# Two half chains per chunk in the mixer of a fused four-layer kernel

### What does this kernel compute?

```python
def body(h, p):
    y = silu(layernorm(h, l1w, l1b))
    y = sconv(y, pr + 1j * pi, lr + 1j * li)   # y convolved along the positions with a decaying, turning exponential
    h = h + y * scl
    y = layernorm(h, l2w, l2b)
    y = silu(einsum('bld,fd->blf', y, w1) + b1_)   # 64 -> 256
    y = einsum('blf,df->bld', y, w2) + b2_         # 256 -> 64
    return (h + y, None)
```

### What was edited?

Each chunk's positions are divided into two halves of 128 positions (times two sequences). Every step of the mixer is now issued twice, for k = 0 and k = 1, on half the columns, and the two halves are put in one after the other at each step, so that they run as two chains. The scans of the second half start from the last column of the first half's; only there the halves depend on each other, and in the carry to the next chunk. The tiles of a chunk are ordered by position, so that tiles 0 and 1 of a chunk are the first half of both sequences. Half 0 has its turn and back columns in bank 5, half 1 in bank 7; the up products of half 0 go to banks 5 and 6, those of half 1 to 6 and 7. The output products no longer use banks 0 and 1, and so no longer wait for a gate product of the feed-forward; they and the transposes that follow take banks 5, 6, 7 and 5. The costs given to the scheduler are written for half-size steps. The number of matrix products is the same but for `up`, which has eight of 128 columns where it had four of 256.

```diff
-CHUNKS = ((0, 1, 4, 5), (2, 3, 6, 7))
+CHUNKS = ((0, 4, 1, 5), (2, 6, 3, 7))
...
+        def xt_bank_free(s, tau):
+            if s == 0:
+                return [("xt_lo", 0, tau - 2)] if tau >= 2 else []
+            if s == 2:
+                return []
+            if tau % TB >= 2:
+                return [("xt_mix", 1, tau - 1)]
+            return [("xt_lo", 2, j) for j in range(TB)] if tau >= TB else [("xt_lo", 0, NT - 2), ("merge", NM - 1), ("lora_x", 1)] if tau == 0 else [("xt_lo", 0, NT - 1)]
...
-                low = "xt_lo" if s != 1 else "xt_mix"
-                put("PE", 1.0, "xt", s, tau, after=(("xn", s, tau), (low, s, tau - (1 if s == 2 else 2)),
-                                                   *((("x_sum", 2, 3), ("xt_lo", 2, 3)) if s == 1 and ch else ())), rank=0)
+                put("PE", 1.0, "xt", s, tau, after=(("xn", s, tau), *xt_bank_free(s, tau)), rank=0)
...
-        def norm(ch, n):
-            source = (("h_zero", ch) if n == 0 else ("h_conv", ch, n - 1) if n % 2 else ("h_mlp", ch, n - 1))
-            put("DVE", 1.4, "h_stats", ch, n, after=(source,), rank=0)
-            put("POOL", 1.0, "h_rstd", ch, n, after=(("h_stats", ch, n),), rank=0)
-            put("DVE", 0.42, "h_centre", ch, n, after=(("h_stats", ch, n),), rank=0)
-            put("DVE", 0.42, "h_norm", ch, n, after=(("h_rstd", ch, n), ("h_centre", ch, n)), rank=0)
-            put("PE", 0.5, "h_turn", ch, n, after=(("h_norm", ch, n),), rank=0)
+        def norm(ch, n, k):
+            source = (("h_zero", ch, k) if n == 0 else ("h_conv", ch, n - 1, k) if n % 2 else ("h_mlp", ch, n - 1, k))
+            put("DVE", 0.85, "h_stats", ch, n, k, after=(source,), rank=0)
+            put("POOL", 1.0, "h_rstd", ch, n, k, after=(("h_stats", ch, n, k),), rank=0)
+            put("DVE", 0.28, "h_centre", ch, n, k, after=(("h_stats", ch, n, k),), rank=0)
+            put("DVE", 0.28, "h_norm", ch, n, k, after=(("h_rstd", ch, n, k), ("h_centre", ch, n, k)), rank=0)
+            put("PE", 0.3, "h_turn", ch, n, k, after=(("h_norm", ch, n, k),), rank=0)
...
+            for k in range(2):
+                put("DVE", 0.3, "h_zero", ch, k, after=[("win", TB * ch + 2 * k + b) for b in range(B)] + [("mixer_in",), ("turns", DEPTH - 1, 1)], rank=0)
...
+                for k in range(2):
+                    norm(ch, n, k)
+                    put("ACT", 0.4, "active", ch, n, k, after=(("h_turn", ch, n, k),), rank=0)
+                    put("DVE", 0.28, "cos_in", ch, n, k, after=(("active", ch, n, k), ("turns", l, 1)), rank=0)
+                    put("POOL", 0.45, "sin_in", ch, n, k, after=(("active", ch, n, k), ("turns", l, 1)), rank=0)
+                    before = [("cos_scan", ch, n, 0), ("sin_scan", ch, n, 0), ("carry", n - 2)] if k else [("carry", n)] if ch else [("decay",)]
+                    put("DVE", 0.45, "cos_scan", ch, n, k, after=[("cos_in", ch, n, k)] + before, rank=0)
+                    put("DVE", 0.45, "sin_scan", ch, n, k, after=(("sin_in", ch, n, k), ("cos_scan", ch, n, k)), rank=0)
+                    put("POOL", 0.45, "cos_out", ch, n, k, after=(("cos_scan", ch, n, k),), rank=0)
+                    put("DVE", 0.28, "sin_out", ch, n, k, after=(("sin_scan", ch, n, k),), rank=0)
+                    put("PE", 0.55, "h_back", ch, n, k, after=(("cos_out", ch, n, k), ("sin_out", ch, n, k), ("scales",)), rank=0)
+                    put("DVE", 0.28, "h_conv", ch, n, k, after=(("h_back", ch, n, k),), rank=0)
...
+                for k in range(2):
+                    norm(ch, n + 1, k)
+                    put("POOL", 0.45, "h_bias", ch, n + 1, k, after=(("h_conv", ch, n, k),))
+                    put("DVE", 0.3, "affine", ch, n + 1, k, after=(("h_turn", ch, n + 1, k),), rank=0)
+                    put("PE", 0.7, "up", ch, n + 1, k, after=(("affine", ch, n + 1, k), *up_bank_free(ch, n + 1, k)), rank=0)
+                    for f in range(2):
+                        put("ACT", 0.45, "gate", ch, n + 1, k, f, after=(("up", ch, n + 1, k),), rank=0)
+                    put("PE", 0.9, "h_down", ch, n + 1, k, after=(("gate", ch, n + 1, k, 1),), rank=0)
+                    put("DVE", 0.28, "h_mlp", ch, n + 1, k, after=(("h_down", ch, n + 1, k), ("h_bias", ch, n + 1, k)), rank=0)
...
-                put("PE", 2.0, "wout", tau, after=(("affine", ch, n),) + ((("full", (1, 3)[ch], 1 - ch, NM - 1),) if tau % TB > 1 else ()), rank=0)
+                put("PE", 1.0, "wout", tau, after=(("affine", ch, n, tau % TB // 2), *wout_bank_free(tau)), rank=0)
...
+        def up_bank_free(ch, n, k):
+            return [("gate", ch, n, 0, 1)] if k else [("gate", ch, n - 2, 1, 1)] if n > 2 else [("h_zero", ch, 1)]
+
+        def wout_bank_free(tau):
+            return {1: [("gate", tau // TB, 2 * DEPTH - 1, 1, 1)], 3: [("xt_lo", 2, tau - 3)]}.get(tau % TB, [])
...
-            return bank[6 if s == 2 else 6 + tau % 2]
+            return wout_bank(tau) if s == 2 else bank[(5, 7)[min(tau % TB, 1)] if s else 6 + tau % 2]
 
         def wout_bank(tau):
-            return bank[(5, 7, 0, 1)[tau % TB]]
+            return bank[(5, 6, 7, 5)[tau % TB]]
+
+        def turn_cols(k):
+            return bank[5 + 2 * k][:, 256 * k:256 * k + P]
+
+        def back_cols(k):
+            return bank[5 + 2 * k][:, 256 * k + P:256 * k + 2 * P]
+
+        def up_cols(k, f):
+            return slice(256 * (1 - k) + f * P, 256 * (1 - k) + f * P + P)
+
+        def steps_of(k):
+            return slice(k * P, (k + 1) * P)
...
+                    nc.gpsimd.tensor_tensor(inv_dev[:, B * i[2]:B * i[2] + B], var_eps[:, B * i[2]:B * i[2] + B], neghalf[:, 0:B], ALU.pow).then_inc(sem("h_rstd"), 1)
...
+                    nc.scalar.activation(g1[:, f, :, steps_of(k)], psum[:, 5 + k:7 + k, up_cols(k, f)], ACT.Silu,
...
+                    for j in range(B * k, B * k + B):
                         ins = nc.vector.bn_stats(mbn[:, j, :], ht[:, j * C:(j + 1) * C])
                     link(ins)
-                    for j in range(4):
+                    for j in range(B * k, B * k + B):
                         ins = nc.vector.bn_aggr(mmv[:, j, :], mbn[:, j, :])
                     link(ins)
-                    nc.vector.tensor_scalar(var_eps[:, :], mmv[:, :, 1], EPS, None, ALU.add).then_inc(sem("h_stats"), 1)
+                    nc.vector.tensor_scalar(var_eps[:, B * k:B * k + B], mmv[:, B * k:B * k + B, 1], EPS, None, ALU.add).then_inc(sem("h_stats"), 1)
                 elif what == "h_centre":
-                    nc.vector.tensor_tensor(hn[:, :].rearrange("p (j c) -> p j c", c=C), ht[:, :].rearrange("p (j c) -> p j c", c=C),
-                                            mmv[:, :, 0:1].to_broadcast([P, 4, C]), ALU.subtract).then_inc(sem("h_centre"), 1)
+                    k = i[2]
+                    nc.vector.tensor_tensor(by_batch(hn, k), by_batch(ht, k), mmv[:, B * k:B * k + B, 0:1].to_broadcast([P, B, C]),
+                                            ALU.subtract).then_inc(sem("h_centre"), 1)
...
+                    after(dve, e, what.replace("scan", "in"), ch, n, k)
+                    if k:
+                        after(dve, e, what, ch, n, 0)
+                    nc.vector.tensor_tensor_scan(scanned[:, steps], pw[:, 3, l:l + 1].to_broadcast([P, P]), turned_in[:, steps],
+                                                 scanned[:, P - 1:P] if k else start[ch], ALU.mult, ALU.add).then_inc(sem(what), 1)
...
-                    for k in range(2):
-                        ins = nc.tensor.transpose(bank[6][:, k * P:(k + 1) * P], hn[:, k * P:(k + 1) * P], ident[:, :])
-                    ins.then_inc(sem("h_turn"), 1)
+                    ch, n, k = i
+                    after(pe, e, "h_norm", ch, n, k)
+                    nc.tensor.transpose(turn_cols(k), hn[:, steps_of(k)], ident[:, :]).then_inc(sem("h_turn"), 1)
...
+                    nc.tensor.matmul(back_cols(k), cos_in[:, steps_of(k)], dscl[:, n // 2, :], start=True, stop=False)
+                    nc.tensor.matmul(back_cols(k), sin_in[:, steps_of(k)], dscl[:, n // 2, :], start=False, stop=True).then_inc(sem("h_back"), 1)
...
-                            ins = nc.tensor.matmul(bank[5 + 2 * b][:, f * HALF:(f + 1) * HALF], w1t[rows, n // 2, f * P:(f + 1) * P], active[rows, :],
-                                                   start=True, stop=True)
+                            ins = nc.tensor.matmul(bank[5 + k + b][:, up_cols(k, f)], w1t[rows, n // 2, f * P:(f + 1) * P],
+                                                   active[rows, steps_of(k)], start=True, stop=True)
...
-                    after(pe, e, "affine", tau // TB, 2 * DEPTH)
-                    if tau % TB > 1:
-                        after(pe, e, "full", *((3, 0) if tau // TB else (1, 1)), NM - 1)
-                    nc.tensor.matmul(wout_bank(tau), active[rows, k * P:(k + 1) * P], wout[rows, :], start=True, stop=False)
+                    after(pe, e, "affine", tau // TB, 2 * DEPTH, k)
```

(2 more changed lines are left out.)

164 lines of the change are left out of this document (68 added, 96 removed).

### What did one profiled run look like?

How to read it: one execution, slowest core, us unless ns; L and a number is a source line. 1 busy time by engine, 2 the same in 40 slices (tenths; PEclk the granted TensorE clock), 3 DMA queues, 4 the chain that set the end, 5 groups by cost and what they waited for, 6 DMA issues and landing times.

```text
span 882.0 us, 12471 instructions
## 1 busy us (share of the span) xinstructions
PE 768.7 (87%) x4387; PEld 560.0 (63%) x4387; DVE 555.0 (63%) x1137; ACT 317.3 (36%) x511; POOL 434.1 (49%) x545
## 2 busy tenths in 40 slices
PE   3799689999999787768998989899699999879995
PEld 3578455555555366556876767676587777568884
DVE  4444276888888359996357586876967455760015
ACT  3011034555555445333323333323353423233420
POOL 3233222345332235365756565747586676565632
PEclk9899867999999779989999899999699999889998
DMA  8001473544552040345683344435144122133301
GB/s 301 0 1 36 132 212 128 190 149 153 158 156 78 1 160 9 121 155 180 197 278 124 123 135 140 128 123 186 47 110 114 48 87 60 36 111 92 85 3 48
DMA packets 56941, 101.34 MB, mean 115 GB/s; under 512 B 13616, under 2 KB 17200, under 8 KB 54704
## 3 DMA queue, kind: packets, MB, share of 16 engines
q1 hardware_dynamic: 54576, 83.78, 30.5%
q0 software_dynamic: 2304, 16.78, 5.3%
HBM read 74.58 MB, written 27.00 MB: 115 GB/s over the span
## 4 chain that ended last, share of the span: by engine, by line
PE 53%; DVE 29%; POOL 7%; issue 5%; ACT 4%; DMA 3%; SPq 0%; DVEq 0%; ACTq 0%; POOLq 0%
PE psum L1421 19%; PE psum L1441 10%; PE psum L1235 7%; DVE negmax L936 5%; PE psum L1342 3%; PE psum L1331 3%; DVE bnst L1004 3%; ACT probs L763 2%; DVE w_hi L949 2%; PE psum L1477 2%; DVE stage_w L1096 2%; DVE hn L1173 1%; DVE x L1017 1%; POOL wd_lo L692 1%; DMA xt_lo<-turned 1%
## 5 line engine op out<-in xcount | busy, mean ns | idle before, releaser
L1421 PE MATMUL psum<-xt_hi,wgu_hi 128*128 128x512 f32 (+1 forms) x352 | 144.9, 412 | 7.3 <-issue 7.3
L692 POOL TENSOR_TENSOR wgu_lo<-raw,wgu_hi 128x512 fp32r<-128x512 f32 (+1 forms) x88 | 119.0, 1358 | 61.7 <-ACT wgu_hi L823 61.5
L1421 PE MATMUL psum<-xt_hi,wgu_lo 128*128 128x512 f32 (+1 forms) x352 | 142.7, 405 | 0.0
L1421 PE MATMUL psum<-xt_lo,wgu_hi 128*128 128x512 f32 (+1 forms) x352 | 142.5, 405 | 0.0
L936 DVE TENSOR_REDUCE negmax<-psum 128x2 f32<-128x1024 f32 (+3 forms) x128 | 104.0, 820 | 33.1 <-PE psum L1290 31.0
L668 POOL TENSOR_SCALAR_AFFINE_SELECT probs<-probs 128x256 f32<-128x256 f32 x128 | 52.3, 409 | 139.4 <-ACT probs L763 139.4
L763 ACT ACTIVATE probs<-psum 128x1024 f32<-128x1024 f32 (+3 forms) x128 | 89.0, 704 | 85.6 <-PE psum L1331 84.1
L1075 DVE TENSOR_TENSOR hf<-sg,psum 128x512 f32<-128x512 f32 (+1 forms) x44 | 30.1, 684 | 101.2 <-PE psum L1421 71.2
L1421 PEld LDWEIGHTS psum<-xt_hi,wgu_hi 128*128 128x128 f32 (+1 forms) x352 | 67.7, 192 | 24.4 <-issue 9.1
L692 POOL TENSOR_TENSOR wd_lo<-raw,wd_hi 128x512 fp32r<-128x512 f32 (+1 forms) x44 | 59.8, 1369 | 39.5 <-ACT wd_hi L830 39.3
L1421 PEld LDWEIGHTS psum<-xt_hi,wgu_lo 128*128 128x128 f32 (+1 forms) x352 | 67.2, 191 | 17.2 <-issue 0.7
(11 more groups left out here) (200 smaller groups left out, 1517.5 us busy)
## 6 DMA issues: line engine op xcount, KB each, us to landing
raw<-full SPq DMA_DIRECT2D x60, 256.0 KB, 2.7
raw<-in_gu_t SPq DMA_DIRECT2D x40, 256.0 KB, 3.7
stage_w<-in_w SPq DMA_DIRECT2D x30, 256.0 KB, 3.2
full<-stage_w SPq DMA_DIRECT2D x30, 256.0 KB, 2.1
turned<-w_hi SPq DMA_DIRECT2D x56, 128.0 KB, 3.5
xt_hi<-turned POOLq DMA_DIRECT2D x7, 1024.0 KB, 5.3
xt_lo<-turned POOLq DMA_DIRECT2D x7, 1024.0 KB, 7.4
turned<-w_lo SPq DMA_DIRECT2D x28, 128.0 KB, 2.4
```

Source lines behind the costliest of these rows:

```text
L692: nc.gpsimd.tensor_tensor(lo, src, hi.bitcast(F32), ALU.subtract).then_inc(sem("w_lo"), 1)
L1421: ins = nc.tensor.matmul(bank[q % 3][0:n, :], (wgu_hi, wgu_lo)[hi_w][:, q % 4, k, 0:n], XT[hi_x][:, k, ch * 512:ch * 512 + 512], start=ite ...
```

### How fast was the old version?

| | |
|---|---|
| time, median of 3 runs | 884.18 us (878.34 to 885.7) |
| profiled execution | 884.07 us, of which the trace spans 882.0 |
| busy over the span: TensorE | 768.7 us (87%) |
| VectorE | 555.0 us (63%) |
| ScalarE | 317.3 us (36%) |
| GpSimd | 434.1 us (49%) |
| TensorE's granted clock, mean | 0.934 of full speed |

### Faster or slower?

Faster: a run takes 1.3% less time than it did.

The changed kernel takes **871.32 us** (median of 4 runs, 869.01 to 875.33) beside 884.08 (878.34 to 885.70): a ratio of 0.987, 95% interval 0.9824 to 0.9916. Its profiled execution took 873.33 us, 871.6 of span.

What follows compares the result with a forecast made beforehand. TensorE was taken to pace two stages, losing time in tails, mixer windows and the windows before. Gains 24.3 + 2 less costs 8.2 and 3.0 make 15.1 us off 884.18: 869 us, range 856 to 889.

Steps and rivals of the forecast that it cites:

- The tails: Stage ends after the mixer: main products cover the chain's last steps; 24.3 of 27.3 us lost, slow clock included, regained.
- The window before: Stage start until the mixer's first turn: first half starts after two of four input products; 2 of 6.4 us back.
- TensorE's added work: Mixer layers: doubled up passes and more switches to and from main products cost 8.2 us in all.
- +0.72 us a layer for `up`: Up product on TensorE: 16 passes of 128 columns would take 1.78 us instead of 1.06 for 8 of 256.
- The second switch: Up product on TensorE: a second change to and from main products costs about 0.2 us a layer.
- The total of the windows: Two mixer windows: 8.2 us of added TensorE work plus 3.0 us of added lost time.
- VectorE and the windows: Mixer windows: VectorE, 85% busy, sets lengths of 91.3 and 80.7 us; 20.2 lost against 17.2, cost 3.0 us.
- VectorE's growth: Mixer windows: doubled instructions and their waiting add 8.4 to 15 us of VectorE work a window, 12 taken.
- the price of a stall: Mixer windows: a stall over 3 us would lower the clock and cost more than itself; not in the sum.
- A: Mixer windows: one half runs on TensorE while the other is elsewhere, only 4.5 us lost; 853 us, chance 0.12.
- B: Mixer windows: VectorE becomes the bound, two-input instructions' second copies each waiting 0.5 us beside GpSimd; 898 us, chance 0.10.
- C: Tails: loss moved, not removed, as late halves make transposes wait and half of 27.3 us stays; 880 us, chance 0.18.

Runs made afterwards that it cites:

- experiment 4: Changed kernel with the planner's durations of the halves' operations set to measured ones, so only instruction order can change: 869.43 us beside 881.79 for the kernel before.
- experiment 9: Kernel before with each mixer's first statistics held back until the second gate product of the stage's third block of hidden rows: 915.07 us beside 882.32.
- experiment 5: Changed kernel with each mixer's first statistics held back until the second gate product of the stage's third block: 866.70 us beside 879.07 for the kernel before.
- experiment 3: Kernel before with each layer's up product issued as 8 products of 128 columns, not 4 of 256, nothing else changed: 877.82 us beside 881.79.
- experiment 1: Changed kernel with its two halves tied together at five places of each step, running as one chain: 907.01 us beside 881.79 for the kernel before.
- experiment 7: Changed kernel, same order, with VectorE's shift and scaling of the second feed-forward's weights left out for all columns but the first: 849.38 us beside 879.07.
- experiment 8: Kernel before, same order, with VectorE's shift and scaling of the second feed-forward's weights left out for all columns but the first: 869.44 us beside 879.07.
- experiment 2: Kernel before with only the new tile order and output banks, without the wait for the last gate product, one chain kept: 883.22 us beside 881.79.

### Why was the prediction right?

869 us was predicted with 856 to 889 as its range; 871.32 was measured. By the medians the gain is 12.8 us, in the profiled executions 10.7, for the 15.1 predicted. The mechanism holds: cover behind the chain takes the hole and the slow clock away, and the fuller VectorE takes part of it back. The steps were sized less well than the sum. Step by step:

**The tails: right in kind, 3 us too much.** 24.3 us were to be gained. Idle time behind the last turns of the first half fell from 15.6 to 3.3 us, 12.3 less. The next stages' first products no longer lose their 4.9 us of slow clock. Inside the tails the rows before show 36.5 us of TensorE busy where the prediction counted 29.6 of work, 6.9 stretched. At full clock not all of that is gone: counted the same way, the tails now hold 39.2 and 35.4 us of work (136 and 120 main products, the rest as before), and TensorE is busy for 40.58 and 37.09, 3.0 stretched. So of the 27.3 us lost, 6.3 are left and not 3; 21.0 were gained. Experiments 4 and 9 show the mechanism from the other side: with 18 main products or none behind the chain, the loss returns. The cover was oversized, though. 62 and 56 products behind the last transposes were all taken to be needed, and experiment 5 takes 70 and 30 away behind the last turns at no loss of time.

**The window before: about right.** Stage 1's took 15.21 us for 22.82. By the prediction's counting its loss fell from 6.4 to 3.7, as only three of the four input products stand in it now: 2.7 back for the 2 predicted. Stage 2's idles for 1.6 us, which nothing in the sum had.

**TensorE's added work: the size and the reason wrong.** 8.2 us were predicted. Experiment 3 shows that the step "+0.72 us a layer for `up`" is zero; the nearest row, conv back, was a bad guide to passes whose columns are halved. The second switch, put at 0.2, costs 0.42 at `up`. Read in the same way at the other steps, conv back costs the same in two halves, and the down products a little less, as each half's shares its interruption with a turn (0.95 us for both, twice, where the down product took 1.78 and a turn 0.22). A layer comes to 4.68 us for 4.37 before: 2.5 us for 8 layers. TensorE's busy time besides main products rose by more, from 38.3 us (189.1 less 647 products at 0.233) to 47.4 (159.0 less 479). Of these 9.1 us, 1.7 are the two input products that have moved into the windows, and up to 1.7 a stretch of slow clock in the second window (0.98 on average, 1.00 before); the rest is not taken apart.

**The total of the windows: right, by luck.** Besides main products the two windows held 50 us before and hold 64 now, 12 more once the moved input products are taken off. The prediction had 8.2 + 3.0 = 11.2. Of the 12 only some 2.5 are added work; the other 9.5 or so are lost time, where 3.0 were foreseen. Two errors of about 6 us cancel.

**VectorE and the windows: right in stage 1, too low in stage 2.** Predicted 91.3 and 80.7 us, measured 91.40 and 84.23. VectorE's growth was set at 12 us a window; against the prediction's own base it is 9.4 and 5.4 (74.97 for 65.6, and 62.03 for 56.65). In the first window that is a smaller filler, not a smaller growth: 8 tiles of weights cost 15.5 us where 13 cost 30.0, 1.9 each for 2.3. The 3.5 us missed in stage 2 come from the share: I took 85% busy for both, and the second window has 74%. So its length did not follow from the sum of VectorE's work. VectorE was late all the same. TensorE waits for it for 4.2 us by the list of waits, and for another 3.0 at the product back, which the list puts to no engine; but there too the product starts 0.1 us after `sin_in` ends on VectorE. The longer of these two waits, with GpSimd beside it:

```profile
662.24 1.57 POOL L725 TENSOR_TENSOR wgu_lo<-raw,wgu_hi 128x512 fp32r<-128x512 f32 x1
662.62 1.34 DVE L1231 TENSOR_TENSOR sin_in<-sin_out,turns 128x128 f32<-128x128 f32 x1
664.06 0.46 PE L1489 MATMUL psum<-dscl,cos_in 128*128 128x128 f32 x2 [2.20 <-issue]
...
666.47 0.63 PE L1456 MATMUL psum<-xt_hi,wgu_lo 128*128 128x512 f32 x1
```

The same instruction takes 0.28 us at 653.01. Soon behind this wait the granted clock is half for 3.4 us, and main products start 0.43 us apart, not 0.23: the price of a stall that the prediction named, for longer ones, and left out of its sum. It foresaw stages of about 149 and 135 us; measured are 149.07 and 140.57. So stage 2 is the step that failed, by 5.6 us, 3.5 of them in this window.

**The rivals.** A (853 us, halves that cover each other): experiment 1 shows the cover, 22.2 and 15.2 us of chain, but it went into a chain that ends earlier and not into fuller windows. B (898 us): VectorE is what TensorE waits for, as experiments 7 and 8 show. But its price, half a microsecond of waiting in each second copy on top of a fixed 0.16, did not come on average: the second copies of the norm's multiplication and of `sin_in` cost 0.36 and 0.56 in all, `cos_in` 0.22 (two at 0.32 for 0.42), the centring and `ht` 0.15. The Trainium skill's rule (SBUF — State Buffer, section "Who interferes with whom") may stand behind the first two; the long `sin_in` above lies beside a GpSimd instruction and ends 0.15 us after it, but no run here separates the cause, and for the others the rule predicted too much. C (880 us, waits before transposes in the tail): excluded by tails of 1.9 and 1.4 us idle. The Trainium skill, Perfetto Trace Analysis, section "Optimizing Scalar/DVE Operations", has the rule that fits: instructions broken up may let work end sooner where an engine is not saturated but leaves others waiting. Experiment 1 bounds it: broken up and tied together, they are a loss.

### What carries over to other kernels?

When two streams share an engine in a fixed order, count how much of the filler stream is left behind the chain's last step: a shortage costs idle time and then the clock (in this kernel 18 products left 9 to 11 us idle, 57 left 2), a surplus gives nothing. Splitting a chain in two raises its cost and pays only through overlap, so measure the split with its overlap taken away before putting the gain down to smaller pieces. And a fuller or a shorter window is no gain by itself: compare the idle time of the bounding engine over the whole stage.

### What did the runs show of the hardware?

- Halving the columns of a product of TensorE and doubling its passes cost 0.03 us on 1.13 (experiment 3).
- An interruption of TensorE's main products by eight passes of 128 columns cost 0.84 us, by eight of 256 columns 1.26, by sixteen of 128 columns 1.29 (changed kernel, kernel before, experiment 3).
- VectorE's scaling of a weight tile on 512 columns, an instruction that neither kernel changed, took 1.07 us on average in the first mixer window before and 0.68 after. What ran beside it is different; the cause was not tried.
- GpSimd's reciprocal roots of 4 columns took 1.13 us, those of 2 columns 0.75 (in the same stretch of the changed kernel): 0.19 us for each column, and so 1.5 for the two halves.
- The start of stage 1, ahead of which these kernels have the same order, lies at 472.8, 474.0 and 473.5 us in the profiles of experiments 2 to 4 and at 479.2 to 480.7 in those of both kernels and of experiments 1, 5 and 9. A pair of profiles can so differ by 7 us without any cause in the change. Most of it is there by 150 us already: the early three have 680 of TensorE's instructions behind them by then, the late five 628 to 636. What makes the difference was not tried.
- After the wait that ended at 664.06 us in the changed kernel the granted clock was half of full speed from 665.7 to 669.1; in the kernel before it was so from 564.3 to 567.7, behind the wait of 3.0 us.
